# Waiting for earlier scatters to land at every eighth scatter of token rows (a two-layer block with a mixture of experts)

**Profile.** The page is one execution under the profiler, slowest core; times in us unless marked ns, Lnnn a source line. Parts: engine busy times, 40 slices in busy tenths (PEclk is TensorE's granted clock), DMA queues, the critical chain, the costliest instruction groups (busy, mean ns, idle before and its releaser), DMA issues.

```text
span 1015.9 us, 22575 instructions
## 1 busy us (share of the span) xinstructions
PE 855.7 (84%) x8768; PEld 593.8 (58%) x8768; DVE 607.6 (60%) x1613; ACT 352.7 (35%) x672; POOL 250.0 (25%) x251
## 2 busy tenths in 40 slices
PE   4876398999967889999999999985669979999950
PEld 3675265666644446556656655553346768889850
DVE  8881867666688787777687677147455332222218
ACT  1412121222214204445535644511524424444423
POOL 1030000000083511000000000043077714544443
PEclk9985699999998867999999999695859989999985
DMA  7994000000004851123123121362011147777747
GB/s 230 333 329 143 0 9 9 8 8 8 8 0 148 244 162 29 44 65 71 29 60 76 26 72 23 70 161 50 3 53 53 50 138 221 215 225 216 224 126 209
DMA packets 110363, 105.34 MB, mean 104 GB/s; under 512 B 47476, under 2 KB 100661, under 8 KB 109333
## 3 DMA queue, kind: packets, MB, share of 16 engines
q1 hardware_dynamic: 105733, 94.79, 33.4%
q0 software_dynamic: 4544, 9.35, 2.7%
HBM read 79.39 MB, written 44.51 MB: 122 GB/s over the span
## 4 chain that ended last, share of the span: by engine, by line
PE 58%; DVE 18%; DMA 9%; SPq 5%; issue 5%; ACT 3%; POOL 2%; DVEq 0%; POOLq 0%
PE bank L1609 5%; PE bank L1760 5%; PE bank L1447 5%; PE bank L1770 5%; PE bank L1458 5%; PE bank L1459 5%; PE bank L1503 4%; DVE sb_arena L1188 4%; PE bank L1551 4%; DMA expert_results<-sb_arena 3%; PE bank L1731 3%; PE bank L1742 3%; PE bank L1529 2%; SPq L511 2%; DMA sb_arena<-in_iota 2%
## 5 line engine op out<-in xcount | busy, mean ns | idle before, releaser
L1188 DVE TRANSPOSE_TENSOR_REDUCE sb_arena<-bank 128x16 f32<-128x512 f32 x192 | 120.3, 685 | 23.1 <-PE bank L1551 21.6
L799 ACT ACTIVATE sb_arena<-bank 128x512 f32<-128x512 f32 x192 | 99.1, 603 | 48.4 <-PE bank L1551 48.4
L854 ACT ACTIVATE sb_arena<-bank,sb_arena 128x256 f32<-128x256 f32 x156 | 65.3, 472 | 96.8 <-PE bank L1760 96.0
L697 POOL DMA_INDIRECT expert_results<-sb_arena x78 | 74.7, 957 | 93.2 <-DVE sb_arena L1340 80.6
L1447 PEld LDWEIGHTS bank<-sb_arena 128*128 128x128 f32 x512 | 67.4, 194 | 47.4 <-issue 25.5
L756 ACT ACTIVATE sb_arena<-bank 128x512 f32<-128x512 f32 x64 | 38.2, 597 | 151.3 <-PE bank L1459 151.3
L1447 PE MATMUL bank<-sb_arena 128*128 128x128 f32 x512 | 69.4, 279 | 15.9 <-DVE sb_arena L1099 15.9
L1760 PE MATMUL bank<-sb_arena 128*128 128x256 f32 x312 | 77.5, 391 | 5.9 <-DMA sb_arena<-in_w 2.8
L1770 PE MATMUL bank<-sb_arena 128*128 128x128 f32 x624 | 75.9, 274 | 0.0
L689 POOL DMA_INDIRECT dispatched_rows<-sb_arena x64 | 62.4, 974 | 51.8 <-DVE sb_arena L1271 33.2
L1099 DVE TENSOR_TENSOR sb_arena<-sb_arena,bank 128x512 f32<-128x512 f32 x64 | 43.6, 684 | 51.6 <-ACT sb_arena L756 51.3
(11 more groups left out here) (231 smaller groups left out, 1436.2 us busy)
## 6 DMA issues: line engine op xcount, KB each, us to landing
sb_arena<-in_w SPq DMA_DIRECT2D x39, 578.0 KB, 4.0
dispatched_rows<-in_padding SPq DMA_DIRECT2D x8, 2064.0 KB, 34.2
sb_arena<-dispatched_rows SPq DMA_DIRECT2D x39, 129.0 KB, 2.3
sb_GATE<-gates SPq DMA_DIRECT2D x2, 2048.0 KB, 6.9
sb_arena<-q_parts SPq DMA_DIRECT2D x8, 512.0 KB, 3.8
sb_arena<-k_parts SPq DMA_DIRECT2D x8, 512.0 KB, 5.4
context_rel<-sb_arena SPq DMA_DIRECT2D x256, 8.0 KB
sb_arena<-expert_results SPq DMA_DIRECT2D x16, 256.0 KB, 5.1
```

Source lines behind the costliest of these rows:

```text
L697: nc.gpsimd.indirect_dma_start(yD[:, :], bass.IndirectOffsetOnAxis(ap=rid[:, k, r:r + 1], axis=0), YS[:, k, r, :], None).then_inc(s_yo[k], 16)
L799: nc.scalar.activation(dst, src, ACT.Exp).then_inc(s_ex, 1)
L1188: v.tensor_reduce(dst.rearrange("p h b -> p (h b)"), bank[r % RING][:, :].rearrange("p (b c) -> p b c", c=32), AX, ALU.max, apply_transpos ...
```

**Old kernel.**

| what | value |
|---|---|
| median of three runs | 1023.51 us (1020.43 to 1023.63) |
| the profiled execution: its time, its span | 1017.71 us, 1015.9 us |
| TensorE matmul busy | 855.7 us, 84% of the span |
| VectorE busy | 607.6 us, 60% |
| ScalarE busy | 352.7 us, 35% |
| GpSimd busy | 250.0 us, 25% |
| the 64 scatters (line 689) | 62.4 us busy, first start at 734.6 us, last at 815.2 us |

**Computes.**

```
logits = jax.nn.relu(xf @ Wr1 + br1) @ Wr2 + br2
gates = jax.nn.softmax(logits, axis=-1)
tg, ti = jax.lax.top_k(gates, K)                 # K = 2
tg = jax.nn.softmax(tg / K, axis=-1)
out = jax.nn.silu(xf @ Ws1 + bs1) @ Ws2 + bs2    # shared expert
for e in range(E):                               # E = 8
    h = jax.nn.silu(xf @ We1[e] + be1[e]) @ We2[e] + be2[e]
    w = jnp.sum(tg * (ti == e), axis=-1)
    out = out + w[:, None] * h
```

**Patch.** Before each half group of eight scatters, other than the first, GpSimd now waits until all scatters issued so far have landed: seven waits, on `s_disp` at 128, 256 and so on up to 896. Nothing else differs.

```diff
                 pool.wait_ge(s_rows, 2 * GC * (g + 1))
                 for k in range(2):
                     pool.wait_ge(s_dest, 2 * g + k + 1)
+                    if g or k:
+                        pool.wait_ge(s_disp, 16 * GN * (2 * g + k))
                     for t in range(g * GN, (g + 1) * GN):
                         nc.gpsimd.indirect_dma_start(
                             xsD[:, :], bass.IndirectOffsetOnAxis(ap=dest[k][:, t:t + 1], axis=0),
```

**Predicted.** TensorE's shared expert ends the stage, with the scatters 1.1 us ahead. Seven waits of 1.5 us make 10.5 us, less 1.1 us slack 9.4, plus 0.6 for TensorE's clock: about 10 us, so 1033.5 us, range 1029 to 1040.

**Effect.** The edit cost 1.2% of the run time.

The changed kernel takes 1034.17 us (median of 10 runs, 1031.99 to 1035.9) against 1021.17 us before (10 runs, 1019.33 to 1025.72): a ratio of 1.0122, 95% interval 1.0104 to 1.0141, which is 1.2% slower, 13.0 us by the medians and 12.5 us by the ratio.

What follows compares the result with a forecast made beforehand.

Steps and rivals of the forecast that it cites:

- The stage's two streams nearly tie, with about 1.1 us of slack: TensorE's shared expert ends the stage at 818.58 us; GpSimd's last scatter has landed at about 817.5, about 1.1 us earlier.
- Each wait costs 1.5 us, 10.5 us in all: In GpSimd's scatter stream, each of seven waits makes one start-to-start step 2.6 to 3.0 us instead of 1.28.
- A landing takes 2.3 us: A GpSimd scatter's data lands 2.3 us after its start; the next scatter starts 0.3 to 0.74 us after that.
- Nothing behind the stage takes the delay back: Expert loads start about 9.4 us later, and the chain of 39 tiles behind them moves by as much.
- A longer idle time of TensorE costs a little more by its clock: TensorE idles longer before the experts, which may slow its first work there by some 1 us; 0.6 us in the sum.
- The strongest way to not slower: Landings seen much sooner: each wait under 0.5 us, 3.5 us in all, about 1026 us or below; within 0.3% 0.08, faster 0.04.

**Why the prediction was right.**

The forecast was 1033.5 us, 10 us slower, from seven waits that each hold GpSimd until its newest scatter has landed; the kernel took 1034.17 us, 13.0 us slower by the medians. That the two times lie within 0.7 us is in part luck: the forecast started from 1023.51 us for the kernel before, which took 1021.17 us beside the changed one, and this made up for most of an increase that was forecast 3 us too small. The mechanism was right. The main cause of the 13 us is this standing still: in the profile GpSimd is idle for 16.1 us at the seven waits, 14.0 us more than at seven scatters before, and the scatter stream grows from 80.61 to 94.29 us; less the 1.1 us by which the scatters used to be early, that is 12.6 us. That the cause is the wait for data on its way is shown, not argued: with six waits for scatters at least eight issues older (and a counter for each half group) the stream took 80.71 us and the time was that of before (ratio 1.0005, 0.9978 to 1.0033); with the same counters and waits for the newest scatters it took 93.95 us (ratio 1.0144, 1.0087 to 1.0201).

- *The stage's two streams nearly tie, with about 1.1 us of slack.* Right. Before, SyncE's loads started 0.06 us after TensorE's shared expert had ended, at 818.58 us; after, the shared expert ended at 818.56 us and the loads started at 832.62 us, 0.08 us behind the last landing. The stage's end passed from TensorE to the scatters.
- *Each wait costs 1.5 us, 10.5 us in all.* Right in kind, too small in size: this is the mis-sized term. A wait replaced 1.28 us from start to start by about 3.05 us, 2.29 us to landing and 0.73 us until the next scatter, so 1.8 us. The forecast had spanned 0.3 to 0.74 us for the second part and taken the middle; the upper end held all seven times, about 1.9 us in all. One of the seven landings took 3.58 us, 1.3 us more. Together the stream grew by 13.68 us, not 10.5.
- *A landing takes 2.3 us.* Right: at six of the seven waits it took 2.27 to 2.36 us, at one 3.58 us. The Trainium skill's page "DMA: Bandwidth & Descriptors", section "Anatomy of one DMA — SWDGE (gpsimd) path", gives about 2.0 us fixed plus the bytes at 436 GB/s. For the 66 KB of a scatter (128 rows of 129 numbers of 4 bytes) an estimate by this formula of the Trainium skill is 2.15 us, somewhat under what the trace has at the six.
- *Nothing behind the stage takes the delay back.* Right: from the end of the second tile's up projections the rest took 184.07 us before and 184.61 us after; in the profiles of the other kernels it took 184.5 to 187.6 us, whatever their waits. The count of waits carries through to the end: by the ratios, three waits cost 3.9 us (1.0038), seven 12.5 us (1.0122), fifteen 22.9 us (1.0223).
- *A longer idle time of TensorE costs a little more by its clock.* Not borne out as put; the forecast also named 1 us for it and added 0.6 us to its sum. The second tile's up projections did take 3.78 us instead of 1.99 in the profile of the changed kernel, at a granted clock of 0.50 up to 848 us. But with fifteen waits TensorE stood idle for 27.75 us and they took 1.99 us, and when useless matmuls kept TensorE at full clock until 6 us before the experts they took 3.78 us. What decides between the two stays open. Its share of the 13 us is an estimate of at most some 2 us (3.78 - 1.99 = 1.79 us for the one slow group), which no measured time confirms.
- *The strongest way to not slower, a landing seen much sooner than recorded, under 0.5 us for each wait.* Did not happen: in the changed kernel GpSimd's idle time at a wait was never under 2.08 us, where 0.30 us is the rule between scatters.

**What to carry to other kernels.**

Here each wait of GpSimd for its own newest scatter held the next issue back until that scatter had landed, for 1.3 to 1.8 us more than the usual gap; waits for scatters at least eight issues older cost nothing that could be seen (80.71 us of stream against 80.61). Where data must have landed, ask how old it is when the wait comes. Price a wait for the newest transfer as landing plus resumption minus one issue step, times the number of waits, minus the slack to the stream that ends the stage, and read that slack from the last landing, not from the end of the last issue: GpSimd's scatter is busy for 0.96 us, while its data has landed 2.3 us after its start. Take the resumption from a row of the same kind of place: with 0.74 us, the upper end that the forecast took from the rows of before, seven waits would have come to 7 x (2.3 + 0.74 - 1.28) = 12.3 us, against 13.68 us measured.

**What was not expected of the hardware.**

GpSimd's time to go on behind a landing that it had waited for depended on the place: 0.27 us between scatters of one run of eight, 0.73 us at the head of such a run, where the wait is recorded as an instruction of its own. And TensorE's clock at the experts' start did not follow the length of its idle time: 0.50 for the first 9 us of the experts in the changed kernel, behind 17.36 us of idle time, full clock from the second tile on behind 27.75 us of idle time with fifteen waits, and 0.50 for the first 9 us of them after 13 us of useless matmuls at 1.00 and a gap of 6 us.
